# Weights and edge list given transposed, and the graph product loaded tile by tile

## The diff under test

The host hands over the output weight as `rows_of(wo)` and the three feed-forward weights as `flat(w)`, both already transposed. The edge list comes as floats, once by chunk column (`edges`) and once by rows (`dst_rows`, destinations only). The transposes on TensorE, with their copies out of PSUM, go; the ternary weights are written straight into their final tiles; the node stage no longer stores the edge list to a scratch tensor. In the output stage the loads of the graph product move from ahead of the loop into it, one per tile, behind the load of the next attention output.

```diff
 # node stage
-            sp.dma_start(src_r[:, :, :], src.rearrange(half, t=2, r=CR)).then_inc(s_edge, 16)
-            sp.dma_start(dst_r[:, :, :], dst.rearrange(half, t=2, r=CR)).then_inc(s_edge, 16)
-            sp.dma_start(w_r[:, :, :], edge_weight.rearrange(half, t=2, r=CR)).then_inc(s_edge, 16)
+            sp.dma_start(dst_f[:, :, :], dst_rows.rearrange("(t r) e -> r t e", t=2)).then_inc(s_rows, 16)
+            sp.dma_start(edge_t[:, :, 0:NC], edges).then_inc(s_edge, 16)
...
-            sp.dma_start(edge_scr, edge_t[:, :, 0:NC]).then_inc(s_edge, 16)
...
-            step(nc.vector.tensor_copy(src_f[:, :, :], src_r[:, :, :]))
-            step(nc.vector.tensor_copy(dst_f[:, :, :], dst_r[:, :, :]))
...
-            step(nc.vector.tensor_copy(edge_t[:, :, 0:NC], ps_t[0][0:TR, 0:3 * NC].rearrange(
-                "p (a c) -> p a c", a=3)))
 # output stage, loads
             for k in range(KD):
                 if k >= 4:
-                    sp.wait_ge(s_tp, 2 * (k - 3))
-                sp.dma_start(w_raw[k % 4][:, :], wo[k * P:(k + 1) * P, :]).then_inc(s_w[k % 4], 16)
+                    sp.wait_ge(s_wlo, k - 3)
+                sp.dma_start(w_raw[k % 4][:, :], wo[k]).then_inc(s_w[k % 4], 16)
                 if k == KD - 1:
-                    sp.dma_start(edge_t[:, :, :], edge_scr).then_inc(s_e, 16)
+                    sp.dma_start(edge_t[:, :, :], edges).then_inc(s_e, 16)
...
-            for j in range(NT):
-                sp.dma_start(y_sb[:, j, :].bitcast(F32), y_scr[j]).then_inc(s_y, 16)
...
             with sp.Fori(0, NT // 2) as i:
                 for s in range(2):
...
+                    sp.dma_start(y_sb[:, bass.ds(i * 2 + s, 1), :].rearrange("p a n -> p (a n)").bitcast(F32),
+                                 y_scr[bass.ds(i * 2 + s, 1), :, :].rearrange("a p n -> p (a n)")).then_inc(s_y, 16)
                     sp.wait_ge(s_add, (i * 2 + s) * 2 + 6)
 # output stage, ScalarE (VectorE alike, with the subtraction)
+            for k in range(KD):
+                act.wait_ge(s_w[k % 4], (k // 4 + 1) * 16)
+                nc.scalar.activation(wt[:, 0, k, :], w_raw[k % 4][:, :], ACT.Copy).then_inc(s_whi, 1)
 # feed-forward operands
-        tern = [sb(f"t_tern{m}", [P, WN], BF16) for m in range(3)]
+        tern = [w[:, :, :].rearrange("p k n -> p (k n)") for w in (wgt, wut, wdt)]
...
-                sp.dma_start(raw[m][:, :], w.rearrange("(a p) n -> p a n", p=P)).then_inc(s_w[m], 16)
+                sp.dma_start(raw[m][:, :], w).then_inc(s_w[m], 16)
...
-                        ins = nc.tensor.transpose(ps_t[n % 2][:, b * P:(b + 1) * P],
-                                                  tern[m][:, a * cols * P + k * P:a * cols * P + (k + 1) * P], ident[:, :])
...
-                nc.scalar.activation(wt[:, :, :].rearrange("p k n -> p (k n)")[:, c * 1024:(c + 1) * 1024],
-                                     ps_t[n % 2][:, :], ACT.Copy).then_inc(s_ev, 1)
 # host
+    def rows_of(w):
+        return w.T.reshape(-1, P, w.shape[0])
+    def flat(w):
+        return rows_of(w).transpose(1, 0, 2).reshape(P, -1)
```

More of the change, by code:

```diff
@@ L30 @@
 OHW = (NT - 1) * TR + P
-PREP_STEPS = 34
+PREP_STEPS = 31
 VC = 4
@@ L38, with node_stage @@
 LN_EPS = 1e-5
-def node_stage(nc, x, src, dst, edge_weight, gnn_w, y_scr, xt_scr, at_scr, edge_scr):
+def node_stage(nc, x, edges, dst_rows, gnn_w, y_scr, xt_scr, at_scr):
     with ExitStack() as ctx:
@@ L71, in node_stage @@
         eps = sb("n_eps", [TR, 1], F32)
[L73 to L76, removed]
         dst_f = sb("n_dstf", [CR, 2, TR], F32)
@@ L113, in node_stage @@
         s_edge = sem("n_edge_loaded")
+        s_rows = sem("n_edge_rows_loaded")
         s_x = [sem(f"n_x_loaded{s}") for s in range(2)]
@@ L150, in _ @@
         def _(sp):
-            half = "(t r e) -> r t e"
-            sp.dma_start(src_r[:, :, :], src.rearrange(half, t=2, r=CR)).then_inc(s_edge, 16)
-            sp.dma_start(dst_r[:, :, :], dst.rearrange(half, t=2, r=CR)).then_inc(s_edge, 16)
-            sp.dma_start(w_r[:, :, :], edge_weight.rearrange(half, t=2, r=CR)).then_inc(s_edge, 16)
+            sp.dma_start(dst_f[:, :, :], dst_rows.rearrange("(t r) e -> r t e", t=2)).then_inc(s_rows, 16)
+            sp.dma_start(edge_t[:, :, 0:NC], edges).then_inc(s_edge, 16)
             for s in range(2):
@@ L165, in _ @@
                 sp.sem_inc(s_xs[s], 16)
-            sp.wait_ge(s_prep, 9)
-            sp.dma_start(edge_scr, edge_t[:, :, 0:NC]).then_inc(s_edge, 16)
             with sp.Fori(0, NT // 2) as i:
@@ L192, in _ @@
                 sp.wait_ge(s_ys[s], (NT // 2 + 1) * 16)
-            sp.wait_ge(s_edge, 64)
         @block.gpsimd
@@ L318, in _ @@
             statistics(0, 0, 16)
-            dve.wait_ge(s_edge, 48)
-            step(nc.vector.tensor_copy(src_f[:, :, :], src_r[:, :, :]))
-            step(nc.vector.tensor_copy(dst_f[:, :, :], dst_r[:, :, :]))
+            dve.wait_ge(s_rows, 16)
             step(nc.vector.tensor_reduce(dmm[:, :, 0:1], dst_f[:, :, :], axis=AX.X, op=ALU.min))
@@ L329, in _ @@
             step(nc.vector.tensor_copy(wbase[:, :], wbase_i[:, :]))
-            dve.wait_ge(s_prep_pe, 1)
-            step(nc.vector.tensor_copy(edge_t[:, :, 0:NC], ps_t[0][0:TR, 0:3 * NC].rearrange(
-                "p (a c) -> p a c", a=3)))
+            dve.wait_ge(s_edge, 16)
             step(nc.vector.tensor_copy(wpart[:, :, 0], edge_t[:, 2, :]))
@@ L341, in _ @@
             step(nc.vector.tensor_tensor(tri[:, :], tri[:, :], even[:, :], ALU.mult))
-            dve.wait_ge(s_prep_pe, 2)
+            dve.wait_ge(s_prep_pe, 1)
             lows = ps_t[1][0:NWT, 0:2 * NC].rearrange("v (m c) -> v m c", m=2)
@@ L358, in _ @@
             step(nc.vector.tensor_scalar(rng[:, 0:1], rng[:, 2:3], float(NC - 1), None, ALU.min))
+            dve.wait_ge(s_prep_pe, 2)
+            step(nc.vector.tensor_copy(rng[:, 2:3], ps_y[0][0:NWT, 0:1]))
             dve.wait_ge(s_prep_pe, 3)
-            step(nc.vector.tensor_copy(rng[:, 2:3], ps_y[0][0:NWT, 0:1]))
-            dve.wait_ge(s_prep_pe, 4)
             step(nc.vector.tensor_copy(table4[:, :], ps_y[1][0:1, 0:4 * NWT]))
@@ L412, in _ @@
             pe.wait_ge(s_ident, 14)
[L413 to L419, removed]
+            pe.wait_ge(s_prep, 3)
             for m in range(2):
@@ L1127, with output_stage @@
 KI = FI // P
-def output_stage(nc, o_scr, wo, x, edge_scr, y_scr, y_sb, x1_scr, norm):
+def output_stage(nc, o_scr, wo, x, edges, y_scr, y_sb, x1_scr, norm):
     CPT = NC // NT
@@ L1141, in sem @@
             return ctx.enter_context(nc.semaphore(name))
-        ident = sb("o_ident", [P, P], F32)
         zero = sb("o_zero", [1, TR], BF16)
@@ L1162, in output_stage @@
         nrm = sb("o_nrm", [TR, 2, 6, NT], F32)
-        ps_t = [ctx.enter_context(nc.psum_tensor(f"o_pst{s}", [P, 512], F32)) for s in range(4)]
-        ps_o = [ps[0:TR, :] for ps in ps_t]
+        ps_o = [ctx.enter_context(nc.psum_tensor(f"o_pso{s}", [TR, 512], F32))[:, :] for s in range(4)]
         ps_h = [ctx.enter_context(nc.psum_tensor(f"o_psh{s}", [TR, 512], F32)) for s in range(2)]
@@ L1173, in output_stage @@
         s_cst = sem("o_const")
-        s_tp = sem("o_transposed")
         s_whi = sem("o_w_high")
@@ L1224, in _ @@
         def _(pool):
-            nc.gpsimd.memset(ident[:, :], 0.0).then_inc(s_cst, 1)
             nc.gpsimd.memset(zero[:, :], 0.0).then_inc(s_cst, 1)
@@ L1231, in _ @@
             nc.gpsimd.memset(wpart[:, :, 0], 1.0).then_inc(s_cst, 1)
-            pool.wait_ge(s_cst, 5)
-            nc.gpsimd.affine_select(out=ident[:, :], in_=ident[:, :], compare_op=ALU.not_equal, fill=1.0,
-                                    base=0, pattern=[[-1, P]], channel_multiplier=1).then_inc(s_cst, 1)
+            pool.wait_ge(s_cst, 4)
             nc.gpsimd.tensor_copy(iota_t[:, :, :], iota_t[:, :, :].bitcast(I32)).then_inc(s_cst, 1)
@@ L1266, in step @@
                 dve.wait_ge(s_hp, steps[0])
[L1268 to L1273, removed]
+            for k in range(KD):
+                dve.wait_ge(s_whi, k + 1)
+                nc.vector.tensor_tensor(wt[:, 1, k, :], w_raw[k % 4][:, :], wt[:, 0, k, :].bitcast(F32),
                                         ALU.subtract).then_inc(s_wlo, 1)
             dve.wait_ge(s_e, 16)
-            dve.wait_ge(s_cst, 8)
+            dve.wait_ge(s_cst, 6)
             step(nc.vector.tensor_scalar(tile_f[:, :, :], edge_t[:, 0:2, :], 1.0 / TR, -0.5 + 0.5 / TR, ALU.mult, ALU.add))
@@ L1347, in _ @@
             pe.sem_inc(s_add, 4)
[L1348 to L1359, removed]
+            pe.wait_ge(s_cst, 1)
+            pe.wait_ge(s_wlo, KD)
             for e in range(2):
@@ L1386 @@
 HIST_STEPS = HIST_SQRT + 5
-HO = FI // P
 LN_STEPS = 17
@@ L1437, in feed_forward_operands @@
         ps_s = [ctx.enter_context(nc.psum_tensor(f"t_pss{m}", [P, 512], F32)) for m in range(3)]
-        ps_t = [ctx.enter_context(nc.psum_tensor(f"t_pst{s}", [P, 1024], BF16)) for s in range(2)]
         s_w = [sem(f"t_loaded{m}") for m in range(3)]
```

(49 more changed lines are left out.)

## The program it belongs to

```python
xn = _layernorm(x)
x = x + _L0_gnn_ref(xn, edge_weight, W, b, src, dst) + _L0_mix_ref(xn[None], wq, wk, wv, wo, rf)[0]
x = x + _L0_ffn_ref(_layernorm(x)[None], w_gate, w_up, w_down)[0]
# _L0_gnn_ref: c = edge_w * rsqrt(w_out[src] * w_in[dst]); agg = segment_sum(xs[src] * c, dst)
#              relu(agg * rsqrt(deg_in) @ W + b)
# _L0_mix_ref: ...; return out @ wo.T
# _L0_ffn_ref: bit(x, w) = einsum('bsi,oi->bso', act_quant(x), weight_quant(w))
#              bit(silu(bit(x, w_gate)) * bit(x, w_up), w_down)
```

## Where the time went without the edit

| what | us |
|---|---|
| median of three runs (1752.07 to 1754.65) | 1753.68 |
| span of the profiled execution | 1750.9 |
| edge list prepared: two casts and one copy on VectorE (L320, L321, L331) | 0.28, 0.29, 0.66 |
| output stage: first instruction at | 1244.70 |
| its first product at, and of how long (48 matmuls) | 1269.17, 13.91 |
| its last x load and last store issued at | 1434.42, 1434.86 |
| feed-forward operands: first instruction at | 1446.22 |
| TensorE busy over the span | 1471.4 (84%) |
| VectorE, ScalarE busy | 1007.9 (58%), 744.6 (43%) |

### Profiler output for the unedited kernel

How to read it: one execution, slowest core, us unless ns; L and a number is a source line. 1 busy time by engine, 2 the same in 40 slices (tenths; PEclk the granted TensorE clock), 3 DMA queues, 4 the chain that set the end, 5 groups by cost and what they waited for, 6 DMA issues and landing times. The chain is left out here.

```text
span 1750.9 us, 29843 instructions
## 1 busy us (share of the span) xinstructions
PE 1471.4 (84%) x9990; PEld 1205.4 (69%) x9991; DVE 1007.9 (58%) x2005; ACT 744.6 (43%) x1181; POOL 144.8 (8%) x250
## 2 busy tenths in 40 slices
PE   1887978759999999999999999999567972799994
PEld 1676766547887968788696877969545862666662
DVE  5776767545547384564737557373515658355553
ACT  2323232244556455555655556465300006345553
POOL 3343433300000000000000000000100000000000
PEclk9999999979999999999999999999877995899996
DMA  4212122250000000000000000000433434112221
GB/s 130 78 59 87 58 73 71 64 198 1 25 27 24 0 27 24 27 24 27 24 0 27 24 27 24 7 32 12 161 136 113 122 111 186 64 65 75 75 75 47
DMA packets 50915, 106.34 MB, mean 61 GB/s; under 512 B 15489, under 2 KB 29739, under 8 KB 50884
## 3 DMA queue, kind: packets, MB, share of 16 engines
q1 hardware_dynamic: 50884, 105.95, 18.5%
HBM read 73.85 MB, written 32.09 MB: 61 GB/s over the span
## 5 line engine op out<-in xcount | busy, mean ns | idle before, releaser
L1021 PE MATMUL a_psg<-a_x,a_wt 128*128 128x500 f32 (+1 forms) x1872 | 398.8, 364 | 14.0 <-DVE a_x L886 11.8
L1021 PEld LDWEIGHTS a_psg<-a_x,a_wt 128*128 128x128 f32 x1872 | 321.4, 195 | 72.5 <-issue 16.9
L897 DVE SCALAR_TENSOR_TENSOR a_r<-a_u,a_psf 125x512 f32<-125x512 f32 (+2 forms) x176 | 110.6, 628 | 183.8 <-ACT a_u L783 183.4
L379 DVE TENSOR_SCALAR n_ohs<-n_iotas,n_edget 125x1256 bf16<-125x1256 int16 x236 | 130.8, 554 | 66.6 <-issue 52.2
L783 ACT ACTIVATE a_u<-a_psf,a_cround 125x512 f32<-125x512 f32 (+2 forms) x176 | 112.9, 646 | 121.3 <-PE a_psf L1089 104.8
L1103 PEld LDWEIGHTS a_psa<-a_kv,a_qf 128*125 128x125 f32 x1280 | 145.3, 189 | 2.0
L1103 PE MATMUL a_psa<-a_kv,a_qf 128*125 128x65 f32 x1280 | 145.1, 271 | 0.0
L472 PE MATMUL n_psa<-n_ohd,n_ohs 125*128 125x75 bf16 x2320 | 108.4, 209 | 37.0 <-DVE n_ohd L382 33.6
L472 PEld LDWEIGHTS n_psa<-n_ohd,n_ohs 125*128 125x128 bf16 x2320 | 96.4, 105 | 43.9 <-DVE n_ohd L382 41.7
L1372 PE MATMUL o_pst<-o_wt,o_oh 128*125 128x512 f32 x480 | 118.0, 406 | 3.9 <-DVE o_oh L1291 3.9
L282 ACT ACTIVATE n_sums<-n_psa 125x375 f32<-125x375 f32 x100 | 43.0, 482 | 180.0 <-PE n_psa L478 176.8
(11 more groups left out here) (274 smaller groups left out, 2375.1 us busy)
## 6 DMA issues: line engine op xcount, KB each, us to landing
f_araw<-at_scr SPq DMA_DIRECT2D x12, 610.4 KB
at_scr<-n_at SPq DMA_DIRECT2D x50, 122.1 KB
n_xin<-in_x_dram SPq DMA_DIRECT2D x12, 500.0 KB
o_of<-o_scr SPq DMA_DIRECT2D x12, 500.0 KB, 11.7
o_x<-in_x_dram SPq DMA_DIRECT2D x12, 500.0 KB
f_xin<-x_scr SPq DMA_DIRECT2D x12, 500.0 KB
a_wraw<-in_L_mix_wk_dram SPq DMA_DIRECT2D x10, 512.0 KB, 3.6
a_wraw<-in_L_mix_wv_dram SPq DMA_DIRECT2D x10, 512.0 KB, 3.5
```

Source lines behind the costliest of these rows:

```text
L379: nc.vector.tensor_scalar(oh_s[par][:, h, :], iota_s[:, :], edge_t[:, 0, bass.ds(c, 1)], None, ALU.is_equal)
L897: nc.vector.scalar_tensor_tensor(out=r, in0=u, scalar=ROUND, in1=fea[UNIT[n] % 3][0:rows, 0:size], op0=ALU.subtract, op1=ALU.subtract).the ...
L1021: ins = nc.tensor.matmul(bank[:, 0:size], wt[:, m, pw, k, :], xa[:, px, k, o:o + size], start=(n == 0), stop=(n == MM - 1))
```

## A guess before measuring

Three successive stretches, chiefly the output stage where queued product loads left TensorE idle, were taken to reach the kernel's end: 27.5 + 5 + 1 = 33.5 us saved, so 1720 us, range 1713 to 1731.

## On the chip

Run time went down by 1.7%.

The changed kernel takes 1722.43 us (median, 1721.55 to 1723.59), against 1752.88 us for the kernel before beside it; the ratio is 0.983, 95% interval 0.9816 to 0.9844. The spans of the profiled executions differ by about as much: 1750.9 and 1719.8 us, 31.1 us. Read from stage to stage in the two traces, this splits as follows.

A forecast was written before the change was run, and what follows sets the result against it.

The forecast's parts named there:

- The main cause: Output stage: ten product loads queued at 1265.66 us delay the third tile's attention output to 1317.12 us; TensorE idles 29.57 us.
- the output stage: Output loop and its end: 29.6 + 2 - 4, counted as 27.5 us saved, the main part of the forecast.
- the hole: TensorE's 29.57 us idle ahead of the third tile in the output stage; should close with one product load per tile.
- the queue needs 13.6 us a tile: Output loop: 9.7 us for load, store and attention output plus 3.9 us product load, slightly above TensorE's 13.0 us tile.
- loads running a tile ahead: Output loop: because loads run a tile ahead, the products should not wait for the queue.
- the last store falls some 4 us behind: End of the output stage: the queue's lateness shows only at the last store, costing some 4 us.
- the term for the attention output: Output loop: attention output's part of the 9.7 us that one tile's load, store and attention output took in the queue.
- its terms, 29.6 + 2 - 4: Output stage: 29.6 us hole, 2 us slow product after it, minus 4 us for the late last store.
- the strongest way to the other side: Output loop: transfers interfere, a tile needs 18 us of queue, ten take 180 us; time about 1763 us; 0.02 slower.
- Feed-forward operands: VectorE paces three weights; only transposes behind the last, 1491.43 to 1496.92 us, lie on the path; 5 us saved.
- Node stage: Two casts and a copy (1.2 us) leave the preparation; wider edge load ahead of x may take some back; 1 us saved.
- the first product starts as before: Output stage: first product still near 1269 us, because the last output weight arrives by the same queue.

## Review

### Why the prediction was right, and where a step missed

Forecast were 1720 us in a range of 1713 to 1731, and 1722.4 us came. The main cause was named: ten loads of the graph product, queued at once ahead of the loop, held back the attention output of the third tile and left TensorE idle for 29.6 us. It is shown from both sides. With only these loads moved into the loop of the kernel before, it took 1728.3 us, 21.5 us less than the 1749.8 us beside it. With them put back ahead of the loop, the changed kernel took 1745.4 us, and TensorE stood idle for 32.3 us again. That kernel, which has the transposed inputs alone, is only 4.4 us below the kernel before.

That the sum came within 2.4 us is in part luck: the output stage gave back 4.7 us less than forecast, and 2.3 us that were not forecast made up for half of it.

Point by point:

- That the hole closes when each tile brings its own product load: right. The third product starts 13.05 us after the second, which is TensorE's own pace.
- That the queue needs 13.6 us a tile, that loads running a tile ahead keep the products from waiting, and that only the last store falls some 4 us behind: this step failed. In the second half of the loop the queue needed 14.4 us a tile, and the products did wait. VectorE stands, in its order, before the next tile's split until that tile's attention output has landed; this tile's one-hot matrices come behind; and TensorE waited for them ahead of the edge count, up to 1.3 us a tile and 3.8 us in all. One product more took 12.93 us at a granted clock of 0.88, instead of 11.4 at 1.00.
- Of the 13.6 us the term for the attention output was too small: 9.7 us for a tile without the product load leave 1.9 for it beside two transfers of 3.9 us, and 14.4 us with three such transfers leave 2.7. Why it took longer stays open.
- The output stage, forecast at 27.5 us less (its terms, 29.6 + 2 - 4, make 27.6): mis-sized. The hole was worth 32.8 us, 29.6 of waiting and 3.3 in the slow edge count and the slow product behind it. The queue took back 10.0 us and not 4: without the hole the loop would have taken about 133.4 us (an estimate, 166.2 - 32.8; with the product loads cut it did take 133.4), it took 138.5, and the tail grew by 4.9. That leaves 22.8 us. That the tail alone is near the 4 us forecast is luck, as it holds only half of the queue's lateness.
- The cause of those 10 us is the queue, and it is shown. Cutting each product load into 120 and 5 rows, with the same bytes, brought the tile back to 13.05 us, the tail from 15.8 to 10.6 us and the time to 1711.0 us, about 10 us less. Letting VectorE do the one-hot matrices first shortened the loop by 5.9 us and lengthened the tail by 5.5, and the time stayed at 1721.4 us: the stage ends when the queue has emptied.
- That a tile needs 18 us of the queue, the strongest way to the other side: it did not come, 14.4 were measured. (Its 1763 us do not follow from its terms: 180 us in place of 166.2, less 6 for the rest, give 1761.5.)
- Feed-forward operands, forecast at 5 us (from 1491.43 to 1496.92 us it is 5.5, not 5.4): right. VectorE paces the three weights as before, and only the transposes behind the last weight went; 50.7 us became 45.7, stayed at 50.6 where only the loads were moved, and was 46.2 with the transposed inputs alone.
- Node stage, forecast at 1 us: borne out where the node products begin, not shown beyond. They begin at 45.5 to 46.0 us in the four kernels with the edge list as floats and at 46.6 and 47.0 us in the two without. Three VectorE steps went, but x was taken up 2 us later behind the wider edge load, at 12.14 instead of 10.15 us. At the start of the output stage kernels with the same stages ahead of it differ by up to 2.2 us, so the 0.95 us seen there proves nothing.
- That the first product starts as before, near 1269 us: it started at 1267.10 us, 1.1 us earlier within its stage. The weight's split no longer goes through TensorE and PSUM, but that this gave the 1.1 us is not settled: from the stage's start to the first product it took 23.4 to 23.6 us in three kernels with the transposed weight, 24.2 in the fourth, and 24.4 and 24.5 in the two without.
- Not forecast: 1.2 us in the feed-forward tiles. All six kernels took between 252.1 and 254.0 us there, and the one with the loads moved alone 252.7, so this is no effect of the transposed inputs.

The Trainium skill, DMA: Bandwidth & Descriptors, section "Why a DMA increments its semaphore by 16 and not by 1", says that a transfer is spread over the largest number of engines, up to 16, that divides the slowest dimension of both its sides. By that rule 125 rows use 5 engines, 120 use 15 and 128 use 16. The traces agree: stretches of 125-row transfers show a DMA share of 0.32 and 131 GB/s, 5/16 being 0.31, the 128-row attention output shows nine tenths, and with the cut at row 120 the product load shows a burst of its own and the wait is gone.

### What to carry to other kernels

Transfers that nobody needs yet should not stand in one queue ahead of those that the loop is waiting for; but moved into the loop they add to every tile's share of the queue, so compare that sum with the tile's compute before counting the whole hole as gain. A queue can be full while the DMA engines' mean share is below a half: look whether slices without work are missing, and at the row counts of the transfers. Where the queue ends a stage, reordering the compute moves a wait without removing it.

### What the runs showed of the hardware

Transfers of 125 rows of 4 KB ran at about 131 GB/s: the product loads alone in the kernel before, at a DMA share of 0.32, and loads and stores mixed in the loop of the changed kernel. Cut into 120 and 5 rows, a product load showed in a stretch of 262 GB/s, which brought a tile from 14.5 to 13.05 us. An attention output of 128 rows, issued among 125-row transfers, had its burst within 4 us and landed 16.4 us after its issue.

With the queue busy without a pause, one issue of a product load held SyncE for 10.03 us (3.02 us in the first tile), and so delayed every transfer that SyncE had to issue after it. With VectorE's one-hot matrices put first, the last such issue held SyncE until 1401.88 us; the last x load went out at 1402.15 us, 5.4 us after the sums that it waited for were ready at 1396.70 us.

In the loop of the changed kernel one product took 12.93 us at a granted clock of 0.88 of full speed, and its neighbours about 11.4 us at 1.00.
